# Wide attention with stacked high and low parts, its bias on GpSimd, and expert registers read later, in a four-layer block

### What is the reference?

```python
# second attention: 16 heads of 64 features, over all 256 rows
xn = _layernorm(x, ln_gamma, ln_beta)
q = (xn @ w_q).reshape(B, SQ, 16, 64)
k, v = split(context @ w_kv, 2, axis=-1)            # 16 heads of 64 each
scores = einsum('bhqd,bhkd->bhqk', q * 64 ** -0.5, k)
attn = softmax(scores, axis=-1)
out = einsum('bhqk,bhkd->bqhd', attn, v).reshape(B, SQ, 1024) @ w_out + b_out
x = x + tanh(g_xattn[1]) * tanh(gate[0]) * out

# feed-forward of the third layer
idx = argmax(x @ Wr + br, axis=-1); g = softmax(x @ Wr + br)[idx]
x = x + tanh(g_ffn[2]) * g * (gelu(xn @ W1[idx] + b1[idx]) @ W2[idx] + b2[idx])
```

### What does the change do?

In wide attention the tiles of q and k are replaced by a stack for each head. ScalarE copies the whole projected bank at once (high parts of k and q), VectorE subtracts once over the whole bank (low parts), and the sync engine's queue moves the parts into place by four DMAs a step: rows 0 to 63 of a head's stack hold k low, k high and q high, rows 64 to 127 hold zero, k high and q low. A matmul over all 128 rows of q with k high then gives high by high and low by high together, and one with k low gives high by low: two matmuls in place of three. Projections run three steps ahead in place of one, and the scaling by 1/8 is moved into the weights of q. The bias is scaled once and added to x by GpSimd, and the matmul of one row is dropped. Loads for later sublayers are issued two a step, and the DMAs that clear the expert rows in DRAM (8 of 1 MB and one smaller) move from the start of wide attention to the first feed-forward.

Elsewhere: the experts' numbers are read into registers in `first_ffn`, 11 before the first rows, 2 behind the turning of the first group, and the last 10 among tiles 1 to 6, and no longer in `roped_attention`; the zero rows of the stack ring are set once in `first_ffn` for the last attention, in place of DMAs in its first five units; and the clearing of spent semaphores by GpSimd comes behind its first work in three sublayers.

```diff
@@ wide_attention, sync engine
+                for m in range(M):
+                    sp.wait_ge(hi_ready, m + 1)
+                    sp.wait_ge(lo_ready, m + 1)
+                    need(sp, n_ready, 2 * (m - SLOTS + 1))
+                    for s in range(2):
+                        r = slice(W64 * s, W64 * (s + 1))
+                        sp.dma_start(stack[0:W64, m % SLOTS, s, :, :].bitcast(F32),
+                                     parts[r, m % 2, 0:3, :].bitcast(F32)).then_inc(in_slot(m)[0], 16)
+                        sp.dma_start(stack[W64:P, m % SLOTS, s, KH:Q + 1, :].bitcast(F32),
+                                     parts[r, m % 2, 1:4:2, :].bitcast(F32)).then_inc(in_slot(m)[0], 16)
...
@@ wide_attention, TensorE
                 def scores(n):
...
-                        pe.matmul(o, qh[:, m % 2, s, q], kh[:, m % 2, :], start=True, stop=False)
-                        pe.matmul(o, qh[:, m % 2, s, q], kl[:, m % 2, :], start=False, stop=False)
-                        i = pe.matmul(o, ql[:, m % 2, s, q], kh[:, m % 2, :], start=False, stop=True)
+                        both = stack[:, m % SLOTS, s, :, :]
+                        pe.matmul(o, both[:, Q, q], both[:, KH, :], start=True, stop=False)
+                        i = pe.matmul(o, both[:, Q, q], both[:, KL, :], start=False, stop=True)
...
-                        i = pe.matmul(o, c.ones[0:1, :], w["bo"], start=False, stop=True)
...
@@ wide_attention, ScalarE
                 def split(m):
                     act.wait_ge(qk_ready, m + 1)
-                    need(act, n_ready, 2 * (m - 1))
-                    for s in range(2):
-                        r = slice(W64 * s, W64 * (s + 1))
-                        act.activation(qh[r, m % 2, s, :], QKB[r, 0:S], ACT.Copy, scale=SC).then_inc(hi_ready, 1)
-                    act.copy(kh[:, m % 2, :], QKB[:, S:2 * S]).then_inc(hi_ready, 1)
+                    if m >= 2:
+                        act.wait_ge(*in_slot(m - 2))
+                    act.copy(parts[:, m % 2, 1:3, :].rearrange("p a n -> p (a n)"), QKB[:, :]).then_inc(hi_ready, 1)
...
@@ wide_attention, VectorE
-                    v.wait_ge(hi_ready, 3 * (m + 1))
-                    for s in range(2):
-                        r = slice(W64 * s, W64 * (s + 1))
-                        v.scalar_tensor_tensor(ql[r, m % 2, s, :], QKB[r, 0:S], SC, qh[r, m % 2, s, :].bitcast(F32),
-                                               ALU.mult, ALU.subtract).then_inc(lo_ready, 1)
-                    v.tensor_tensor(kl[:, m % 2, :], QKB[:, S:2 * S], kh[:, m % 2, :].bitcast(F32),
-                                    ALU.subtract).then_inc(lo_ready, 1)
+                    v.wait_ge(hi_ready, m + 1)
+                    v.tensor_tensor(parts[:, m % 2, 0:4:3, :], QKB[:, :].rearrange("p (a n) -> p a n", a=2),
+                                    parts[:, m % 2, 1:3, :].bitcast(F32), ALU.subtract).then_inc(lo_ready, 1)
...
@@ wide_attention, GpSimd
+                    if m % NP == 4 and m // NP < B:
+                        xs = c.x[:, TPB * (m // NP):TPB * (m // NP + 1), :]
+                        g.tensor_tensor(xs, xs, scaled_bias[:].unsqueeze(1).broadcast_to([P, TPB, D]),
+                                        ALU.add).then_inc(biased, 1)
...
@@ roped_attention, TensorE
-                pe.wait_ge(expert_ready, 1)
-                R.own_expert = [pe.value_load(R.ex[0:1, i:i + 1], min_val=0, max_val=E - 1) for i in range(SORTED_TILES)]
...
@@ first_ffn, TensorE
+                def load_experts(count):
+                    for i in range(len(own_expert), min(len(own_expert) + count, NTL)):
+                        own_expert.append(pe.value_load(R.ex[0:1, i:i + 1], min_val=0, max_val=E - 1))
+
+                load_experts(11)
...
                 turn_rows(0)
+                load_experts(2)
                 for i in range(NTL + 2):
+                    if i in (1, 2):
+                        load_experts(3)
+                    elif 3 <= i < 7:
+                        load_experts(1)
```

More of the change, by code:

```diff
@@ L204, in banded_attention @@
     SHIFT_ROW = 3 * DH
-    stack_loads = lambda u: 16 * sum(7 if stacks or n >= RING else 6 for n in range(u % RING, u + 1, RING))
+    stack_loads = lambda u: 16 * sum(7 if n >= RING else 6 for n in range(u % RING, u + 1, RING))
     pre = f"L{L}_"
@@ L271, in stack @@
                                          src).then_inc(stacked[u % RING], 16)
-                    if stacks or u >= RING:
+                    if u >= RING:
                         sp.dma_start(QS[SHIFT_ROW:SHIFT_ROW + 2, r, :, :].bitcast(F32),
@@ L337, in scores @@
                             pe.wait_ge(ones_in, 16)
+                            pe.wait_ge(arrive.rows_set, 16)
                     masked = not masked_by_max(h)
@@ L786, with __init__ @@
     STEPS = 12
-    def __init__(self, sb, place):
+    def __init__(self, sb, place, rows_set):
+        self.rows_set = rows_set
         part = iter(np.cumsum([0, NT * E, NT * E, (NT + 1) * E, P]))
@@ L847, in roped_attention @@
      po_ready, resid, st_ready, mv_ready, rstd_ready, xn_ready, xT_ready, xnT_ready, zeroed, kf_ready, k_turned,
-     v_turned, gated_bias, biased, made, lg_ready, route, rank_ready, w1_high, w1_low, table, expert_ready) = (
+     v_turned, gated_bias, biased, made, lg_ready, route, rank_ready, w1_high, w1_low, table) = (
         sem(n) for n in (
@@ L1407, in _ @@
                 chain(v.tensor_reduce(R.exf[:], R.past[:], AX.X, ALU.add))
-                v.tensor_copy(R.ex[:], R.exf[:]).then_inc(expert_ready, 1)
+                chain(v.tensor_copy(R.ex[:], R.exf[:]))
                 chain(v.tensor_scalar(R.row_step[:], R.tiles_of[:], float(-P), float(B * S), ALU.mult, ALU.add))
@@ L1590, in _ @@
                     sp.dma_start(dst, src).then_inc(s, 16)
+                clear = c.zrow[:, 0:D].unsqueeze(1)
+                for start in range(0, NO_ROW + ZERO_ROWS, B * S):
+                    rows = c.rows[start:min(start + B * S, NO_ROW + ZERO_ROWS), :].rearrange("(p t) d -> p t d", p=P)
+                    sp.dma_start(rows, clear.broadcast_to([P, rows.shape[1], D])).then_inc(c.rows_cleared, 16)
             @block.scalar
@@ L1633, in _ @@
                                     xh[:, q, :].bitcast(F32), ALU.subtract).then_inc(xl_ready, 1)
+                c.clear_spent(g)
                 rounds = 0 if store else 2 if double else 1
@@ L1797, in _, with first_ffn @@
                     ln_step(NC - 1, 2)
-def first_ffn(c, w, tgate, R, KS):
+def first_ffn(c, w, tgate, R, QS, KS):
     nc, a = c.nc, c.a
@@ L1850, in _ @@
                     sp.dma_start(bias_down[half:half + 1, :].bitcast(F32), split[E * F // P:, :].bitcast(F32)).then_inc(bias_placed, 16)
+                zeros = QS[3 * DH:3 * DH + 2].rearrange("p r h n -> p (r h) n").bitcast(F32)
+                sp.dma_start(zeros, c.zrow[0:2, :].unsqueeze(1).broadcast_to([2, RING * HU, S])).then_inc(R.rows_set, 16)
                 for k in range(NG):
@@ L2587, in wide_attention @@
     ct_in = [ct0, ct1]
+    bias_scaled, biased = sem("bias_scaled"), sem("residual_biased")
     wh_ready, wl_ready, th_ready, tl_ready = (sem(n) for n in ("weights_high", "weights_low", "tokens_high", "tokens_low"))
+    AHEAD, SLOTS = 3, 4
+    KL, KH, Q = range(3)
+    stacked = [sem(f"stacked{i}") for i in range(SLOTS)]
+    in_slot = lambda m: (stacked[m % SLOTS], 64 * (m // SLOTS + 1))
     CHUNKS = [("Wq", 0), ("Wk", 0), ("Wv", 0), ("Wv", 1), ("Wq", 1), ("Wk", 1)]
@@ L2593, in wide_attention @@
         ct = sb("ct", [P, 2, S])
[L2594 to L2597, removed]
+        parts = sb("parts", [P, 2, 4, S], F32R)
+        stack = sb("stack", [P, SLOTS, 2, 3, S], F32R)
         split_w = {k: [sb(k + n, [P, H * W64], F32R) for n in ("h", "l")] for k in ("Wq", "Wk", "Wv")}
@@ L2607, in wide_attention @@
         g2 = sb("g2", [P, 1])
+        scaled_bias = sb("scaled_bias", [P, D])
         st = sb("st", [P, TPB, 6])
@@ L2616, in _, with context @@
             def _(sp):
-                for b in range(B):
-                    if b >= 2:
-                        sp.wait_ge(tl_ready, 2 * (b - 1))
+                def context(b):
+                    need(sp, tl_ready, 2 * (b - 1))
                     sp.dma_start(ct[:, b % 2, :], c.a["ctxT"][:, b * S:(b + 1) * S]).then_inc(ct_in[b % 2], 16)
-                    if b == 1:
-                        for s, dst, src in next_loads:
+                context(0)
+                context(1)
+                for m in range(M):
[9 more added lines that the diff above has]
+                    if m >= 2:
+                        for s, dst, src in next_loads[2 * (m - 2):2 * (m - 1)]:
                             sp.dma_start(dst, src).then_inc(s, 16)
[L2624 to L2627, removed]
+                    if m % NP == NP - 1 and m // NP + 2 < B:
+                        context(m // NP + 2)
             @block.tensor
@@ L2644, in project @@
                     b, p = divmod(m, NP)
```

(76 more changed lines are left out.)

8 lines of the change are left out of this document (2 added, 6 removed).

### What does the profiler show before the change?

How to read it: one execution, slowest core, us unless ns; L and a number is a source line. 1 busy time by engine, 2 the same in 40 slices (tenths; PEclk the granted TensorE clock), 3 DMA queues, 4 the chain that set the end, 5 groups by cost and what they waited for, 6 DMA issues and landing times. The chain is left out here.

```text
span 1514.3 us, 29037 instructions
## 1 busy us (share of the span) xinstructions
PE 1281.2 (85%) x9236; PEld 1046.2 (69%) x9236; DVE 1013.5 (67%) x3176; ACT 783.4 (52%) x1905; POOL 584.9 (39%) x985
## 2 busy tenths in 40 slices
PE   3899878996699999999685888881966899789998
PEld 2777655896588888888584666651855778568886
DVE  5788544355587777778556777852335888487776
ACT  1456543200687777777430545550322556468886
POOL 6477710001254444444355001113325777712222
PEclk9999979898799999999895899975986999799999
DMA  3643020000900000000004652200216643044110
GB/s 72 108 70 57 10 70 1 1 2 9 256 23 5 2 5 5 1 2 2 1 1 57 96 98 42 42 9 23 48 41 102 110 82 40 2 58 84 49 50 14
DMA packets 68198, 66.22 MB, mean 44 GB/s; under 512 B 8769, under 2 KB 55874, under 8 KB 68050
## 3 DMA queue, kind: packets, MB, share of 16 engines
q1 hardware_dynamic: 66290, 60.76, 21.2%
q0 software_dynamic: 1760, 3.61, 1.2%
HBM read 31.36 MB, written 12.58 MB: 29 GB/s over the span
## 5 line engine op out<-in xcount | busy, mean ns | idle before, releaser
L2836 POOL TENSOR_SCALAR L_pn<-L_pn,L_rs 128x256 f32<-128x256 f32 x128 | 138.7, 1083 | 191.8 <-DVE L_rs L2858 189.1
L483 ACT ACTIVATE L_pt<-bank 128x384 f32<-128x384 f32 x256 | 122.3, 491 | 73.6 <-PE bank L353 72.0
L587 POOL TENSOR_SCALAR_AFFINE_SELECT L_pt<-L_pt 128x254 f32<-128x254 f32 x256 | 105.0, 410 | 78.5 <-ACT L_pt L483 77.0
L2792 ACT ACTIVATE L_pn<-bank,L_nm 128x256 f32<-128x256 f32 x256 | 119.3, 474 | 23.2 <-DVE L_nm L2881 23.2
L342 PE MATMUL bank<-L_k_stack,L_q_stack 128*128 128x192 f32 x512 | 123.6, 331 | 8.6 <-DVE L_mx L652 8.6
L2212 DVE TENSOR_TENSOR F_hl<-F_hs,F_hh 128x512 fp32r<-128x512 f32 x128 | 102.1, 824 | 36.0 <-ACT F_hh L2148 35.8
L593 POOL TENSOR_SCALAR_AFFINE_SELECT L_pt<-L_pt 128x254 f32<-128x254 f32 x256 | 104.9, 410 | 0.0
L353 PE MATMUL bank<-L_q_stack,L_k_stack 128*128 128x192 f32 x512 | 100.5, 282 | 4.7 <-DMA L_q_stack<-L_sh 4.5
L1257 DVE TENSOR_REDUCE L_mx<-bank 128x2 f32<-128x512 f32 x128 | 85.0, 679 | 28.9 <-PE bank L954 28.3
L342 PEld LDWEIGHTS bank<-L_k_stack,L_q_stack 128*128 128x128 f32 x512 | 91.7, 210 | 14.1 <-DVE L_mx L652 11.7
L2881 DVE TENSOR_REDUCE L_nm<-bank 128x2 f32<-128x512 f32 x128 | 87.5, 684 | 19.9 <-PE bank L2668 18.7
(11 more groups left out here) (463 smaller groups left out, 3695.2 us busy)
## 6 DMA issues: line engine op xcount, KB each, us to landing
L_q_stack<-L_parts SPq DMA_DIRECT2D x144, 64.0 KB
L_k_stack<-L_parts SPq DMA_DIRECT2D x144, 64.0 KB
expert_rows<-zrow SPq DMA_DIRECT2D x8, 1024.0 KB, 9.6
F_gb<-gate_rows SPq DMA_DIRECT2D x32, 256.0 KB, 3.9
L_ct<-in_ctxT SPq DMA_DIRECT2D x32, 128.0 KB, 4.9
place_middle<-in_F_W SPq DMA_DIRECT2D x16, 256.0 KB, 5.4
place_last<-in_F_W SPq DMA_DIRECT2D x16, 256.0 KB, 5.1
place_first<-in_F_W SPq DMA_DIRECT2D x9, 256.0 KB
```

The lines of the kernel that those rows point to most:

```text
L483: act.activation(pt[:, n % PR, :, :], src, ACT.Exp, scale=scale).then_inc(p_ready, 1)
L587: g.affine_select(out=far, in_=far, compare_op=ALU.is_ge, fill=0.0, base=-1, pattern=[[WINDOW, TPB], [-1, P - 1]], channel_multiplier=1).t ...
L2792: act.activation(pn[:, n % 4, t, :], NPS[n % 2][:, t * S:(t + 1) * S], ACT.Exp, bias=nm[:, n % 4, t:t + 1], accum_out=sm[:, n % 4, t:t + 1 ...
L2836: g.tensor_scalar(pn[:, n % 4, 0, :], pn[:, n % 4, 0, :], rs[:, n % 4, 0:1], None, ALU.mult).then_inc(norm0_ready, 1)
```

### How fast was the old version?

| | before |
|---|---|
| median of three executions | 1514.53 us |
| profiled execution, its own time | 1516.07 us |
| its span in the trace | 1514.3 us |
| TensorE busy (matmuls) | 1281.2 us, 85% of the span |
| VectorE busy | 1013.5 us, 67% |
| ScalarE busy | 783.4 us, 52% |
| GpSimd busy | 584.9 us, 39% |
| hardware DMA queue | 66290 packets, 60.76 MB, 21.2% of the time of 16 engines |
| mean granted clock of TensorE | 0.908 |
| wide attention, first to last score matmul | 385 to 724 us |

### What did the forecast say?

TensorE was taken to bound wide attention, busy 49.81 of 50 us. From 1514.5 us, 63 for wide attention, 9 for the register reads and 3 for its start were subtracted: about 1440 us, range 1416 to 1472.

### Did it help?

The kernel now needs 4.0% less time.

| | before | after |
|---|---|---|
| median of the executions | 1513.97 us (4) | 1452.01 us (4) |
| profiled execution's span | 1514.3 us | 1450.5 us |
| TensorE busy | 1281.2 us | 1231.9 us |
| hardware DMA queue | 60.76 MB, 21.2% of 16 engines' span | 102.79 MB, 33.6% |
| mean granted clock | 0.908 | 0.914 |

The kernel takes 0.9595 of its time before, with a 95% interval of 0.9561 to 0.9628: it is 62 us faster.

A forecast was written before the change was run, and what follows sets the result against it.

The forecast's parts named there:

- wide attention: In wide attention: 80 us of matmuls dropped, less 17 us for new bubbles, leaving a gain of 63 us.
- the border of the third layer: Where the third layer's first gather starts: moving register reads away from ahead of it gains about 9 us.
- The score matmul that was dropped: In wide attention: dropping one of three score matmuls saves 256 times 284 ns, or 72.8 us.
- The 16 bias matmuls: In wide attention: dropping the bias matmuls from TensorE saves 7.3 us.
- The bubbles that did not come: In wide attention: VectorE and ScalarE, still over 85% busy, in order, with two score banks, cause bubbles costing 17 us.
- The DMA traffic: In wide attention: 42 MB of copies could set the step at 7 us, about 1610 us total; slower overall: chance 0.05.
- The registers: Third layer's border: 23 reads at about 0.67 us, 13 us holding the gather; ten among tiles, some 7 us, partly hidden.
- The small terms: Wide attention's shorter start, with semaphore clearing behind GpSimd's first work, and the clearing DMAs leaving it give 3 us more.

### Why was the prediction right, and which of its terms were not?

**The sign and the size.** Forecast were 1440 us and 1416 to 1472; measured were 1452. The two parts that were to carry the gain did: wide attention gave 47.0 us (63 forecast, and part of another 3), the border of the third layer and the feed-forward behind it 11.4 us (9 forecast). That the total came out 12 us from the forecast and inside the range is in part luck: the matmuls were priced 40 us too high, and 17 us taken back for waits that did not come made up for a good part of it.

**The main cause.** TensorE bounds wide attention before and after, issuing with next to no gaps at full clock (busy 49.81 and 50.00 us of 50), so what is taken from its queue comes off the time. The score matmul that was dropped, 256 times, was worth 30 us: with a third score matmul put back into the changed kernel it took 1482.3 us in place of 1451.3. The 16 bias matmuls, priced at 7.3 us in the forecast, were worth about 9.7 us by the steps of the trace (13.4 us by the medians with them put back). Some 7 us of the stage's 47 remain, and the traces say where most of them lie. Over 48 steps in the middle 3.6 us: there the score matmuls that come directly behind a turning of probabilities started 4.1 us in all behind it before (18 of them) and 0.5 us after (19), and six weight loads that waited 2.6 us for the low part of k there no longer wait. In the first eight steps 2.7 us: they take 45.7 us from the first projection in place of 52.2, and only 3.8 us of that are matmuls dropped. What did it there was not separated.

**The term that was mis-sized.** The prediction priced the dropped matmuls by their mean duration, 256 times 284 ns or 72.8 us. Their price is the spacing of starts, 0.119 us, so 30.4 us; putting 256 of them back cost 31.0 us. The window that it read for the bound already held the counter-evidence: 382 matmuls of some 0.3 us each cannot lie in 50 us one behind the other. The Trainium skill, Perfetto Trace Analysis, section Identifying the Most-Contended Engine, says that the busy share of matmuls is not a good measure of how close a kernel is to its roofline, because they are pipelined. This trace shows them overlapping, 0.28 us long and 0.12 us apart; that their summed durations overstate what leaving them out is worth is what these runs add.

**The bubbles that did not come.** 17 us were taken back for waits between engines. There were none in the middle of the stage in the changed kernel: PE is busy 219.70 of 219.70 us over 48 steps, with a step of 4.58 us (from 5.28) and not of 4.05. The first error fed the second: a step forecast too short left VectorE and ScalarE too little room (over 85% busy by the forecast, 80% and 79% in the trace), and the two offset each other in the sum. But the fear had ground. In the kernel before with only the third matmul left out, 15.5 us came off and not 30: with VectorE at 83% and ScalarE at 81% TensorE waited for the low parts of k. In the changed kernel the same matmul is worth its full 31 us. Two things differ, the lighter splits (VectorE 1.27 to 0.68 us a step, ScalarE 1.13 to 0.59 us) and the projections three steps ahead; which of them gave the other half was not separated.

**The DMA traffic.** The strongest way to a slower time was that copies of 42 MB set the step at 7 us. The engines' share did rise to 0.6, yet only ScalarE waits, 0.7 us in all: from the first of a step's four issues to the last landing it is about 4.8 us (1.8 until the fourth is issued, 3.0 on the way), and three steps ahead are 13.7 us. The danger was the distance, not the bytes. With projections only one step ahead the kernel took 1712.2 us, each step 8.6 us, and TensorE's score matmuls waited 176 us for the copies with the DMA engines at a share of 0.32. About a third of that loss (66.6 of 193.4 us over 48 steps) is not idle time but the same matmuls shown longer, at a clock of 0.84 in place of 1.00.

**The registers.** The 23 reads took 15 us at the end of a block, and some 12 us of them held the gather behind it; with the reads put back there, the way from the last matmul of the third attention to the first of its feed-forward went from 16.3 to 28.2 us. The prediction came to 9 us by charging about 4 us for the ten reads among the tiles, which cost nothing that shows. The border did give only 9.5 us, but for another reason, which the prediction did not see: the fourth gather, which the first matmul needs, took 5.3 us to land in place of 2.5 us. The DMA that sets the zero rows of the stack ring, moved to this place by the change, is issued just ahead of it; that this is the cause is likely, but no run moves it alone. So this term came out right by two errors of opposite sign.

**The small terms.** 3 us were given to the start of wide attention. The first scores in fact start 7 us later (at 392.3 against 385.2 us), for three projections and the copies lie ahead of them, and by the second step this is regained (396.8 against 399.6 us). Over the first eight steps the start is 2.7 us shorter than the dropped matmuls account for, near the 3 us; whether for the reasons given was not tested. The last attention took 3.9 us less (177.7 against 181.6 us), but it varied by 3 us from kernel to kernel where nothing of it differed: 176.6 to 179.5 us in the other runs with the change, 179.6 us in the kernel before with only the third score matmul left out. What its zero rows are worth stays open.

### What carries over to other kernels?

Price a matmul by the distance between two starts, and test it by the count: busy time divided by the number of instructions in a full window must come out near it. Before taking work off the engine that binds, look at the engines in one order with it: they can hold it up before they are full. Here they did so at 83% and 81%, and not at 80% with lighter work and three steps of distance, so the share alone does not decide it; what the binding engine's weight loads and matmuls wait for does. And when a DMA is moved, look at what is issued beside it in its new place. A way through DMA may cost no time at all if the producer runs far enough ahead, and 13% of the kernel if it does not; count the distance in steps times the length of a step against issue plus landing.

### What did the runs show of the hardware?

- Matmuls of 256 columns with fp32r operands, at a clock of 1.00 and without gaps, are shown 0.28 us long and start 0.12 us apart; 256 more of them cost 31.0 us.
- A matmul of one row (1x128 by 128, f32) has a mean duration of 0.32 us for each of its two records, but such a matmul cost 0.61 us of TensorE's time (7.3 us for 12 of them).
- Loads of a register from SBUF on TensorE's queue come one in 0.64 us, and ten of them put among tiles with matmuls did not lengthen the stage (74.0 us with them, 73.8 us without).
- A gather by indirect DMA took 5.1 to 5.5 us to land where a DMA of zero rows (80 KB) was issued 0.2 to 0.4 us ahead of it, and 2.4 to 2.5 us in the two kernels where it was not.
- With copies inside SBUF at 152 GB/s and a DMA share of 0.6 the main operations stayed within 1%: VectorE's maxima took 0.684 us before and 0.687 us after, ScalarE's exponentials 0.474 and 0.477 us, GpSimd's scaling 1.083 us in both.
- TensorE's clock stayed at 1.00 (2.4 GHz) over windows in which it was busy throughout, and averaged 0.86 in a run in which it worked 70% of the same stage.
